# A graph network's first edge stage: copied columns for every third group instead of every fourth, and their addresses loaded at the end of the slot before

## The chip, the cores and the metric

The kernel runs on one core of a Trainium2 chip. The metric is device time in microseconds (us), the median of three executions. A core has five engines with instruction streams of their own: TensorE (PE; its weight loads are PEld), VectorE (DVE), ScalarE (ACT), GpSimd (POOL) and SyncE (SP). They wait for each other on semaphores. The stream of an engine is read by its sequencer, which loads registers, computes addresses and waits on semaphores itself, and hands compute instructions to the engine behind it. In the profile the sequencers' own instructions stand under DVEq, ACTq, SPq and so on, and are not counted as busy time.

## The reference, cut to what matters

There are 6250 nodes and 200,000 edges, sorted by their target, and 128 features. The first layer passes messages over the edges; the second is an attention over the same edges.

```
h = relu(layernorm(x))                              # 6250 x 128
# layer 0
msg_in = concat([h[src], h[dst], edge_attr])        # 200000 x 384
m = relu(msg_in @ msg_W1 + msg_b1) @ msg_W2 + msg_b2
agg = segment_sum(m, dst)
u = relu(concat([h, agg]) @ upd_W1 + upd_b1) @ upd_W2 + upd_b2
x = x + layer_norm(h + u) * gamma + beta
# layer 1: attention over src, dst, 4 heads of 32
h = relu(layernorm(x)); x = x + elu(gat(h, src, dst))
```

## The kernel before, in words

Edges are taken in 391 groups (`k.groups`) of `EG` = 512, four rows `J` of 128 edges each. Eight groups make a round (`U` = 8), one per slot of a ring of eight buffers; the whole program is written out without loops, one slot after another, on each engine.

The first layer's product with `msg_W1` is split. The part of the source node is made once per node, in a table `tab_a` in device memory, and row `src` of it is fetched for each edge: an indirect DMA for 128 edges, issued by POOL in `gather_sources`, four for a group. The edge attributes are read by SP's DMAs and multiplied on PE, and the target's part comes from a window of 32 nodes, `tab_b`. For group g:

- SP loads the attributes and the rows of `dst`, up to eight groups ahead, and the window.
- PE transposes the attributes (slot g), ACT copies them to SBUF (`m_attr_t`, slot g), and PE multiplies them in slot g+1 (`m_hp` counts that).
- DVE makes the masks `m_hot_t` and `m_hot` in slot g (`m_masks`), and in slot g+1 adds the gathered rows to PE's product (`m_pre`, counted by `m_sum`). For that it waits for the group's gathers.
- ACT applies relu (`m_hid`, slot g+1), PE sums over equal targets in slot g+2, DVE adds that to `acc` in slot g+3.
- Between these, each slot carries an eighth of the node work for one tile of 128 nodes (`act_tile`, `act_sources`, `dve_tile`, `pe_tile`).

POOL may run ahead: gather g waits for `m_sum` of group g-8, and its later rows for `m_agg`, `m_masks` and `m_hp` of groups g-10, g-6 and g-7 (the three `paces`).

One gather of some groups is replaced. Where `picked(k, g)` holds (every fourth group from 11 on, 95 of them), row 3 of the group isn't gathered. Its 128 node columns are copied out of `HT`, the transposed node features in SBUF, into `k.lone`, and PE multiplies them with `k.w1[:, 0, :]` itself. `fetch_picked` (SP) brings the 128 values of `src`, `placed` (ACT) turns them into byte addresses in `k.places` (the first 128 words of `gen_base` or `gen_win_id`, in turn), and `pick_columns` runs on DVE and ACT in four slots: it loads 16 addresses into 16 registers with one TENSOR_LOAD, then issues 16 copies of one column each, whose source address is a register. DVE's 16 and ACT's 16 lie behind each other in `k.places`: in slot i of four DVE takes words 32i to 32i+15 and ACT words 32i+16 to 32i+31. [...] 

The second edge stage (`edges_attention`) has the same device in `late_pick`, for every eighth group, which the change doesn't touch: in each slot DVE loads 6 registers from word 16i and ACT loads 10 from word 16i+6. `window_starts` loads the window positions of a round, 8 registers from a multiple of 8 words, 7 in the last round (groups 384 to 390).

Of the kernel before, what the change touches and what calls it, by code (L numbers as in the profile page):

```python
# [17 lines left out]
U8 = mybir.dt.uint8  # L18
# [3 lines left out]
P = 128  # L22
# [4 lines left out]
U = 8  # L27
# [3 lines left out]
LATE = 4  # L31
DEEP = 12
AHEAD = 6
V = 4
PICKED = P // V
BY_VECTOR = 16
LATE_PICKED = P // U
LATE_BY_VECTOR = 6
PIECE = 7
# [11 lines left out]
def after(eng, sem, count):  # L51

    if isinstance(count, int) and count <= 0:
        return
    eng.wait_ge(sem, count)
# [871 lines left out]
    return g % V == V - 1 and U <= g < k.groups - 1  # L927


def placed(nc, act, k, m, g):  # L930

    n, i = (g + SOONER + 1) // V, (g + SOONER + 1) % V
    if i or not picked(k, n * V + V - 1):
        return
    first = U // V
    act.wait_ge(m["m_ids"], 16 * (n - first + 1))
    after(act, m["m_picked_v"], (n - 1 - first) * V)
    after(act, m["m_picked_s"], (n - 1 - first) * V)
    act.activation(k.places[n % 2], k.ids[n % 2], ACT.Copy, scale=4.0, bias=float(k.ht_at)
                   ).then_inc(m["m_places"], 1)  # L940


def pick_columns(nc, eng, k, m, g, first, many, move, done):

    n, i = (g + SOONER) // V, (g + SOONER) % V
    if not picked(k, n * V + V - 1):
        return
    if i == 0:
        if n == U // V:
            eng.wait_ge(k.s_ht, k.n_ht)  # L950
        eng.wait_ge(m["m_places"], n - U // V + 1)
        after(eng, m["m_hp"], (n - 1) * V if n - 2 >= U // V else 0)
    first += i * PICKED
    _, places = nc.values_load_multi_w_load_instructions(
        k.places[n % 2][:, first:first + many], engines=[eng.engine], min_val=k.ht_at, max_val=k.ht_at + 4 * (k.N - 1),
        skip_runtime_bounds_check_because="src names rows of the node features, as the gathers take it")
    for q in range(many):
        last = move(k.lone[:, n % 2, first + q:first + q + 1].bitcast(U8),  # L958
                    k.HT[:].bitcast(U8)[:, bass.ds(places[q] - k.ht_at, 4)])
    last.then_inc(done, 1)  # L960


def fetch_picked(sp, k, m, src, n):

    g = n * V + V - 1
    if not picked(k, g):
        return
    if n - 2 >= U // V:
        sp.wait_ge(m["m_places"], n - 2 - U // V + 1)
    if n > U // V:  # L970
        sp.wait_ge(m["m_ids"], 16 * (n - U // V))
    sp.dma_start(k.ids[n % 2].rearrange("o (p a) -> o p a", a=1),
                 src[g * EG:(g + 1) * EG].rearrange("(o p j) -> o p j", o=1, j=J)[:, :, J - 1:J], allow_slow_non_contiguous=True
                 ).then_inc(m["m_ids"], 16)
# [102 lines left out]
def edges_mlp(nc, t, k, sems):  # L1077
# [4 lines left out]
    with ExitStack() as ctx:  # L1082
# [374 lines left out]
        def slot(rnd, u):  # L1457

            return (rnd, u) if u < U else (rnd + 1, u - U)
# [108 lines left out]
        def fast_sync(sp):  # L1568
            def body(rnd, slots, _):
                if isinstance(rnd, int) and rnd == 0:  # L1570
                    load_edges(sp, 0, 0)
                    store_early(sp, 0)
                    load_edges(sp, 1, 1)
                    early_stored(sp, 0)
                    sp.wait_ge(k.s_tops, k.n_tops)
                    load_targets(sp, 0, 0)
                    store_early(sp, 1)
                    load_edges(sp, 2, 2)
                    early_stored(sp, 1)
                    for u in range(1, U):  # L1580
                        load_targets(sp, u, u)
                        if u + 2 < U:
                            load_edges(sp, u + 2, u + 2)
                    sp.wait_ge(k.s_wtc, 1)
                    fetch_picked(sp, k, s, t["src"], U // V)
                    return
                for u in slots:
                    g = rnd * U + u
                    hold(sp, s["m_hp"], g + 1 - U)
                    if u % 2 == 0:  # L1590
                        hold(sp, s["m_masks"], g + 2 - U)
                    load_edges(sp, g, u)
                    if u == 0:
                        if not (isinstance(rnd, int) and rnd < 2):
                            sp_ahead(sp, rnd - 2)
                            hold(sp, s["n_bst"], 16 * (rnd - 2))
                    load_targets(sp, g, u)
                    if u % V == 2:
                        fetch_picked(sp, k, s, t["src"], (g + 2) // V)
                    if not (isinstance(rnd, int) and rnd < 4):  # L1600
                        if u == 2:
                            sp_left(sp, rnd - 4)
                        if u == 6:
                            sp_right(sp, rnd - 4)

            rounds(sp, k.groups, body, 0)
            nums = [one.num for one in k.early.all]
            assert sorted(nums) == list(range(min(nums), max(nums) + 1))
            sp.sem_clear(range(min(nums), max(nums) + 1))
            for b in range(NR - 4, alone):  # L1610
                sp_left(sp, b)
                sp_right(sp, b)
            sp_pair(sp)
            sp.wait_ge(s["n_bst"], 16 * (k.groups // U - 1))
            sp.wait_ge(s["n_lout"], 16 * (alone + 1))
            sp.wait_ge(s["n_rout"], 16 * (alone + 1))
# [19 lines left out]
        def fast_tensor(pe):  # L1636
# [13 lines left out]
            def body(rnd, slots, tail):  # L1650
                for u in slots:
# [6 lines left out]
                    if at := before(rnd, u, 1, tail):  # L1658
                        g, q = at[0] * U + at[1], at[1]
                        hold(pe, s["m_masks"], g + 1)  # L1660
                        hold(pe, s["m_attr"], g + 1)
                        if picked(k, g):
                            n = g // V % 2
                            pe.wait_ge(s["m_picked_v"], g + 1 - U)
                            pe.wait_ge(s["m_picked_s"], g + 1 - U)
                        for j in range(J):
                            e = slice(j * P, (j + 1) * P)
                            here = j == J - 1 and picked(k, g)
                            pe.matmul(p_hid[q % 2][:, e], lhsT=attr_t[q % 2][:, e], rhs=k.w1[:, 2, :],  # L1669
                                      start=True, stop=False)  # L1670
                            if here:
                                pe.matmul(p_hid[q % 2][:, e], lhsT=k.lone[:, n, :], rhs=k.w1[:, 0, :],
                                          start=False, stop=False)
                            last = pe.matmul(p_hid[q % 2][:, e], lhsT=hot_t[q % 2][0:3 * W, e], rhs=r.win[q][:],  # L1674
                                             start=False, stop=True)
                        last.then_inc(s["m_hp"], 1)
# [18 lines left out]
        def fast_scalar(act):  # L1695
# [7 lines left out]
            def body(rnd, slots, tail):  # L1703
                for u in slots:
                    act_tile(act, *slot(rnd, u))
                    if not tail:
                        g = rnd * U + u
                        after(act, s["m_attrp"], g + 1)
                        act.activation(attr_t[u % 2][:], p_attr[u % 2][:], ACT.Copy).then_inc(s["m_attr"], 1)  # L1709
                        placed(nc, act, k, s, g)  # L1710
                        pick_columns(nc, act, k, s, g, BY_VECTOR, PICKED - BY_VECTOR,
                                     lambda out, col: act.activation(out, col, ACT.Copy), s["m_picked_s"])  # L1712
                    act_sources(act, *slot(rnd, u))
                    rows(rnd, u, tail)

            rounds(act, k.groups, body, 2)
            for rnd, u in rest_slots(2):
                act_tile(act, rnd, u)
# [10 lines left out]
        def fast_vector(dve):  # L1729
            def body(rnd, slots, tail):  # L1730
                for u in slots:
                    if not tail:
                        g = rnd * U + u
                        hold(dve, r.s_in[u], n_in[u] * (rnd + 1))
                        dve.tensor_scalar(hot_t[u % 2][0:3 * W, :], r.row[u], k.win3_id[0:3 * W, bass.ds(g, 1)],
                                          None, ALU.is_equal)
# [2 lines left out]
                            scalar=k.base[:, bass.ds(g, 1)],  # L1739
                            in1=k.dst_t[:, bass.ds(g, 1), :].rearrange("p a j -> p (a j)").unsqueeze(2)  # L1740
                            .to_broadcast([P, J, W]), op0=ALU.add, op1=ALU.is_equal).then_inc(s["m_masks"], 1)
                        pick_columns(nc, dve, k, s, g, 0, BY_VECTOR, dve.tensor_copy, s["m_picked_v"])
                    if at := before(rnd, u, 1, tail):
                        g, q = at[0] * U + at[1], at[1]
                        dve.wait_ge(s["m_masks"], g + 1)
# [20 lines left out]
                                          ALU.add).then_inc(s["m_agg"], 1)  # L1766
                    if tail and u == tail:
                        dve_pair_ahead(dve)
                    dve_tile(dve, *slot(rnd, u))

            rounds(dve, k.groups, body, 3)
            for rnd, u in rest_slots(3):
                if u == 3:
# [900 lines left out]
```

## Time and profile before

| | us |
|---|---|
| median of three executions | 3847.66 (3846.76 to 3848.25) |
| the profiled execution: its span, first to last instruction | 3844.1 |
| busy: PE, DVE, ACT, POOL | 2932.3, 2991.9, 2702.5, 2862.8 |
| first edge stage, first to last gather | 49.15 to 1893.94 |
| second edge stage, first gather | 1912.98 |

The profile is one execution; the median of the shown runs is 3.6 us above its span. Busy time leaves out what sequencers do. "Idle before ... issue" is time in which an engine waited for nothing that the profile shows, which takes in its sequencer's own work.

### The profile page before, as it was taken

To read this page: it belongs to the slowest core of one execution; us is meant where nothing else is said; L and a number is where in the kernel's file an instruction comes from. 1 tells how busy PE (TensorE), PEld (TensorE's weight loads), DVE (VectorE), ACT (ScalarE), POOL (GpSimd) and SP (SyncE) were. 2 spreads that over 40 slices of the span, in tenths; PEclk is the share of its full clock that TensorE was granted. 3 is DMA by queue.
4 is the path that set the end of the run, shared out by engine and by line. 5 is a ranking of instruction groups with operands and counts; after the bars stand their busy time and mean duration, and the time that the engine had idled before them with its cause. 6 is when DMAs were issued, how large, how long until landed. Compare 5 with 4: busy or idle time off the path is not lost.

```text
span 3844.1 us, 84917 instructions
## 1 busy us (share of the span) xinstructions
PE 2932.3 (76%) x19349; PEld 2486.1 (65%) x19349; DVE 2991.9 (78%) x18185; ACT 2702.5 (70%) x13876; POOL 2862.8 (74%) x3038
## 2 busy tenths in 40 slices
PE   6788888888888888888767677767666767766776
PEld 5777788788777877787645555555555555555554
DVE  5677777777777777777568888888888888888887
ACT  4666666666666666666467777777777777777775
POOL 6777777777777777777677777777777777777775
PEclk8887877877888788878789999999999999999999
DMA  7455555555555555555343333333333333333332
GB/s 198 136 144 140 144 140 146 141 144 140 142 141 146 144 141 141 144 144 141 90 125 89 89 89 89 87 89 89 90 89 90 89 90 89 89 87 89 90 90 57
DMA packets 359405, 445.23 MB, mean 116 GB/s; under 512 B 169093, under 2 KB 215523, under 8 KB 358895
## 3 DMA queue, kind: packets, MB, share of 16 engines
q1 hardware_dynamic: 262911, 243.79, 21.7%
q0 software_dynamic: 95584, 195.75, 21.1%
q8 instruction: 160, 2.62, 0.3%
q14 instruction: 350, 2.87, 0.2%
q10 hardware_dynamic: 400, 0.20, 0.0%
HBM read 416.16 MB, written 23.28 MB: 114 GB/s over the span
## 4 chain that ended last, share of the span: by engine, by line
POOL 64%; issue 21%; PE 6%; DMA 4%; DVE 2%; ACT 2%; SPq 0%; DVEq 0%; ACTq 0%; POOLq 0%
POOL t_ring L1009 36%; POOL m_ring L997 28%; DMA m_ring<-tab_a,src_t 3%; PE bank L1669 2%; PE bank L1645 1%; PE bank L1656 1%; DVE m_pre L1752 1%; DMA tab_a<-m_pre 0%; DVE lone L958 0%; PE bank L1674 0%; ACT m_hid L1700 0%; ACT lone L1712 0%; DMA tab_x<-X 0%; SPq L2177 0%; DMA X<-in_x_dram 0%
## 5 line engine op out<-in xcount | busy, mean ns | idle before, releaser
L1009 POOL DMA_INDIRECT t_ring<-tab_l,src_t x1518 | 1440.4, 949 | 480.5 <-issue 462.0
L997 POOL DMA_INDIRECT m_ring<-tab_a,src_t x1469 | 1398.1, 952 | 459.5 <-issue 444.8
L1669 PE MATMUL bank<-w,m_attr_t 128*128 128x128 f32 x3128 | 702.0, 352 | 6.1 <-ACT m_attr_t L1709 5.2
L1712 ACT ACTIVATE lone<-HT 128x4 uint8 x6080 | 621.3, 190 | 69.5 <-issue 55.3
L1645 PE MATMUL bank<-m_hot,m_hid 128*128 128x32 f32 x3128 | 481.8, 302 | 229.4 <-ACT m_hid L1700 226.6
L1669 PEld LDWEIGHTS bank<-w,m_attr_t 128*128 128x128 f32 x3128 | 607.3, 241 | 47.4 <-DVE m_hot L1737 11.3
L1645 PEld LDWEIGHTS bank<-m_hot,m_hid 128*128 128x128 f32 x3128 | 450.9, 221 | 283.8 <-ACT m_hid L1700 275.9
L1752 DVE TENSOR_TENSOR m_pre<-bank,m_ring 128x512 f32<-128x512 f32 (+1 forms) x391 | 255.6, 654 | 411.8 <-DMA m_ring<-tab_a,src_t 328.0
L2434 PE MATMUL bank<-t_hot_t,t_win 96*128 96x512 bf16 x391 | 149.5, 382 | 556.1 <-DMA t_ring<-tab_l,src_t 489.6
L1700 ACT ACTIVATE m_hid<-m_pre 128x512 f32<-128x512 f32 x391 | 246.1, 629 | 426.7 <-DVE m_pre L1752 377.7
L958 DVE COPY lone<-HT 128x4 uint8 x6080 | 494.8, 195 | 62.6 <-issue 60.1
L2496 ACT ACTIVATE lone<-X 128x4 uint8 x3680 | 392.2, 190 | 187.8 <-issue 187.0
L2419 PE MATMUL bank<-t_zt,att_wn 128*128 128x512 f32 x782 | 449.0, 658 | 14.1 <-DVE t_zt L2597 14.1
L2411 PE MATMUL bank<-t_a_edge,t_ring 128*128 128x128 f32 x3128 | 442.9, 288 | 5.4 <-DVE t_cd L2591 5.4
L2434 PEld LDWEIGHTS bank<-t_hot_t,t_win 96*128 96x128 bf16 x391 | 37.7, 96 | 632.1 <-issue 499.0
L2411 PEld LDWEIGHTS bank<-t_a_edge,t_ring 128*128 128x128 f32 x3128 | 406.7, 203 | 7.0 <-DVE t_cd L2591 7.0
L1674 PE MATMUL bank<-m_win,m_hot_t 96*128 96x128 bf16 x1564 | 393.6, 252 | 0.0
L2426 PEld LDWEIGHTS bank<-ident,t_a_row 128*128 128x128 f32 x1564 | 201.5, 145 | 220.3 <-issue 164.3
L2469 ACT ACTIVATE t_z<-bank 128x512 f32<-128x512 f32 x391 | 231.1, 591 | 131.1 <-PE bank L2437 127.8
L907 DVE COPY lone<-X 128x4 uint8 x2208 | 218.2, 206 | 134.3 <-issue 132.4
L1656 PE MATMUL bank<-ident,m_ring 128*128 128x128 f32 x1564 | 297.7, 324 | 11.3 <-DMA m_win<-tab_b 11.3
L2576 DVE TENSOR_TENSOR t_new<-bank,t_shrink 32x32 f32<-32x32 f32 x1564 | 289.8, 185 | 16.5 <-issue 0.3
(267 smaller groups left out, 6110.1 us busy)
## 6 DMA issues: line engine op xcount, KB each, us to landing
m_ring<-in_edge_attr_dram SPq DMA_DIRECT2D x390, 256.0 KB
t_rows<-dst_rows SPq DMA_DIRECT2D x196, 256.0 KB
m_rows<-dst_rows SPq DMA_DIRECT2D x196, 192.0 KB
t_ring<-tab_l,src_t POOLq DMA_INDIRECT x1518
m_ring<-tab_a,src_t POOLq DMA_INDIRECT x1469
m_win<-tab_b SPq DMA_DIRECT2D x391, 24.0 KB
t_win<-tab_r SPq DMA_DIRECT2D x391, 24.0 KB
tab_b<-n_b SPq DMA_DIRECT2D x47, 96.0 KB
```

The costliest lines, as they stand in the source:

```text
L958: last = move(k.lone[:, n % 2, first + q:first + q + 1].bitcast(U8), k.HT[:].bitcast(U8)[:, bass.ds(places[q] - k.ht_at, 4)])
L997: pool.indirect_dma_start(out=r.got[u][0:rows, j, :], out_offset=None, in_=k.tab_a, in_offset=bass.IndirectOffsetOnAxis(ap=k.src_t[0:rows, ...
L1009: pool.indirect_dma_start(out=r.got[u][0:rows, j, :], out_offset=None, in_=k.tab_l, in_offset=bass.IndirectOffsetOnAxis(ap=k.src_t[0:rows, ...
L1645: pe.matmul(p_agg[q % 2][:, 0:W], lhsT=hid[q % 2][:, j, 0:P], rhs=hot[q % 4][:, j, :], start=(j == 0), stop=(j == J - 1))
L1656: last = pe.transpose(p_attr[u % 2][:, j * P:(j + 1) * P], attr[u][:, j, :], k.ident[:])
L1669: pe.matmul(p_hid[q % 2][:, e], lhsT=attr_t[q % 2][:, e], rhs=k.w1[:, 2, :], start=True, stop=False)
L1674: last = pe.matmul(p_hid[q % 2][:, e], lhsT=hot_t[q % 2][0:3 * W, e], rhs=r.win[q][:], start=False, stop=True)
L1712: lambda out, col: act.activation(out, col, ACT.Copy), s["m_picked_s"])
L1752: last = dve.tensor_tensor(pre[q % 2][:, 0:some], p_hid[q % 2][:, 0:some], r.got[q].rearrange("p j d -> p (j d)")[:, 0:some], ALU.add)
L2411: pe.matmul(p_nd[q % 2][:, 0:P], lhsT=r.got[g % r.deep][:, j, :], rhs=a_edge[q % 2][:, j, :], start=(j == 0), stop=(j == J - 1))
L2419: pe.matmul(p_e[q % 2][:], lhsT=k.att_wn[:], rhs=zt[q % 2][:], start=True, stop=True).then_inc(s["t_ep"], 1)
L2496: lambda out, col: act.activation(out, col, ACT.Copy), s["t_pick_s"])
```

## The change

Every third group is picked, from group 8 on: 8, 11, ..., 389, 128 groups. The 128 columns of a picked group are now copied in three slots, as 43, 43 and 42, of which DVE takes 22, 21 and 21 and ACT 21, 22 and 21. So in the three slots DVE's loads start at words 0, 43 and 86 of `k.places` and ACT's at words 22, 64 and 107.

`pick_columns` is cut in two. `pick_load` waits and loads the registers; it now stands at the end of the slot before: on DVE behind the addition to `acc` and ahead of `dve_tile`, on ACT behind relu (`rows`). `pick_move` issues the copies where `pick_columns` stood. The counts of the waits are fitted to the new period.

```
-V = 4
-PICKED = P // V
-BY_VECTOR = 16
+V = 3
+PICKS = (43, 43, 42)
+BY_VECTOR = (22, 21, 21)
...
+FIRST = -(-(U + 1 - V) // V)
...
-def pick_columns(nc, eng, k, m, g, first, many, move, done):
+def pick_load(nc, eng, k, m, g, by_vector):
 
     n, i = (g + SOONER) // V, (g + SOONER) % V
     if not picked(k, n * V + V - 1):
-        return
+        return None
     if i == 0:
-        if n == U // V:
+        if n == FIRST:
             eng.wait_ge(k.s_ht, k.n_ht)
-        eng.wait_ge(m["m_places"], n - U // V + 1)
-        after(eng, m["m_hp"], (n - 1) * V if n - 2 >= U // V else 0)
-    first += i * PICKED
+        eng.wait_ge(m["m_places"], n - FIRST + 1)
+        after(eng, m["m_hp"], (n - 1) * V if n - 2 >= FIRST else 0)
+    first = sum(PICKS[:i]) + (0 if by_vector else BY_VECTOR[i])
+    many = BY_VECTOR[i] if by_vector else PICKS[i] - BY_VECTOR[i]
     _, places = nc.values_load_multi_w_load_instructions(
         k.places[n % 2][:, first:first + many], engines=[eng.engine], min_val=k.ht_at, max_val=k.ht_at + 4 * (k.N - 1),
         skip_runtime_bounds_check_because="src names rows of the node features, as the gathers take it")
-    for q in range(many):
+    return n, first, places
+
+
+def pick_move(k, loaded, move, done):
+
+    if loaded is None:
+        return
+    n, first, places = loaded
+    for q, place in enumerate(places):
         last = move(k.lone[:, n % 2, first + q:first + q + 1].bitcast(U8),
-                    k.HT[:].bitcast(U8)[:, bass.ds(places[q] - k.ht_at, 4)])
+                    k.HT[:].bitcast(U8)[:, bass.ds(place - k.ht_at, 4)])
     last.then_inc(done, 1)
...
-                    if u % V == 2:
+                    if (g + 2) % V == 0:
                         fetch_picked(sp, k, s, t["src"], (g + 2) // V)
...
-                            pe.wait_ge(s["m_picked_v"], g + 1 - U)
-                            pe.wait_ge(s["m_picked_s"], g + 1 - U)
+                            pe.wait_ge(s["m_picked_v"], (g // V - FIRST + 1) * V)
+                            pe.wait_ge(s["m_picked_s"], (g // V - FIRST + 1) * V)
...
# ACT, in each slot
-                        placed(nc, act, k, s, g)
-                        pick_columns(nc, act, k, s, g, BY_VECTOR, PICKED - BY_VECTOR,
-                                     lambda out, col: act.activation(out, col, ACT.Copy), s["m_picked_s"])
+                        placed(act, k, s, g)
+                        pick_move(k, loaded.get(g), lambda out, col: act.activation(out, col, ACT.Copy), s["m_picked_s"])
                     act_sources(act, *slot(rnd, u))
                     rows(rnd, u, tail)
-
+                    if not tail and g + 1 < k.groups:
+                        loaded[g + 1] = pick_load(nc, act, k, s, g + 1, False)
...
# DVE, in each slot
-                        pick_columns(nc, dve, k, s, g, 0, BY_VECTOR, dve.tensor_copy, s["m_picked_v"])
+                        pick_move(k, loaded.get(g), dve.tensor_copy, s["m_picked_v"])
...
+                    if not tail and g_now + 1 < k.groups:
+                        loaded[g_now + 1] = pick_load(nc, dve, k, s, g_now + 1, True)
                     dve_tile(dve, *slot(rnd, u))
```

DVE before, a slot in the middle of the first edge stage: masks, register load, copies, the sum with the gathered rows (`m_pre`), the addition to `acc`, and one instruction of the node tile (L1383).

```order
L1735 TENSOR_SCALAR m_hot_t<-m_rows,win_id 96x512
L1737 SCALAR_TENSOR_TENSOR m_hot<-iota_w,base,dst_t 128x128
L954 TENSOR_LOAD gen_win_id
L958 COPY lone<-HT 128x4 x16
L1747 TENSOR_REDUCE m_hot_n<-m_hot 128x32
L1752 TENSOR_TENSOR m_pre<-bank,m_ring 128x512
L1764 ISA
L1764 TENSOR_TENSOR acc<-acc,bank 128x2x32
L1385 TENSOR_SCALAR acc<-ones 128x2x128
```

DVE with the change, a slot in the same stage:

```order
L1750 TENSOR_SCALAR m_hot_t<-m_rows,win_id 96x512
L1752 SCALAR_TENSOR_TENSOR m_hot<-iota_w,base,dst_t 128x128
L969 COPY lone<-HT 128x4 x21
L1762 TENSOR_REDUCE m_hot_n<-m_hot 128x32
L1767 TENSOR_TENSOR m_pre<-bank,m_ring 128x512
L1779 ISA
L1779 TENSOR_TENSOR acc<-acc,bank 128x2x32
L957 TENSOR_LOAD gen_win_id
L1391 TENSOR_TENSOR n_tiles<-n_tiles,n_b 128x128
```

The load has gone from between the masks and the copies to behind the addition to `acc`, and it brings in the registers of the next slot's copies.

ACT before, one slot: the node tile's instruction, the attributes' copy, register load, copies, relu.

```order
L1367 ACTIVATE n_tiles<-bank 128x128
L1709 ACTIVATE m_attr_t<-bank 128x512
L954 TENSOR_LOAD gen_base
L1712 ACTIVATE lone<-HT 128x4 x16
L1700 ACTIVATE m_hid<-m_pre 128x4x128
```

ACT with the change, one slot and the start of the next:

```order
L1721 ACTIVATE m_attr_t<-bank 128x512
L941 ACTIVATE gen_win_id<-wr 1x128
L1723 ACTIVATE lone<-HT 128x4 x21
L1712 ACTIVATE m_hid<-m_pre 128x4x128
L957 TENSOR_LOAD gen_win_id
L1368 ACTIVATE n_sd<-n_mv,eps 128x1
```

On ACT too the load stands behind the slot's last large instruction (relu), and ahead of the next slot's tile work and attributes' copy.

## Rows read from the trace of the kernel before

**Rows 1.** Windows of the trace: start and end us, length, busy time by engine.
```profile
400.00:1800.00 1400.00, 1185.96 (x8262) 1103.32 (x8261) 1030.99 (x7093) 942.49 (x5903) 1060.24 (x1115) 0.80 0.52 143
2000.00:2200.00 200.00, 141.82 (x879) 107.03 (x878) 170.77 (x947) 154.65 (x679) 151.24 (x161) 0.96 0.36 89
```

**Rows 2.** The page's groups of instructions: the gathers of both edge stages.
```profile
L1009 POOL DMA_INDIRECT t_ring<-tab_l,src_t x1518 | 1440.4, 949 | 480.5 <-issue 462.0
L997 POOL DMA_INDIRECT m_ring<-tab_a,src_t x1469 | 1398.1, 952 | 459.5 <-issue 444.8
```

**Rows 3.** Timeline of POOL: start us, us; first and last gathers of the first stage.
```profile
49.15 1.46 POOL L997 DMA_INDIRECT m_ring<-tab_a,src_t  x1 [11.93 <-issue]
...
1893.94 0.90 POOL L997 DMA_INDIRECT m_ring<-tab_a,src_t  x1 [0.30 <-issue]
1912.98 1.13 POOL L1009 DMA_INDIRECT t_ring<-tab_l,src_t  x1 [18.15 <-DMA tab_l<-m_attr_t]
```

**Rows 4.** Waits, 400 to 1800 us: total us, times, longest.
```profile
POOL m_ring L997 <- issue: 327.7, 1075, 0.3
ACT m_hid L1700 <- DVE m_pre L1752: 271.7, 200, 4.4
DVE m_pre L1752 <- DMA m_ring<-tab_a,src_t: 239.7, 150, 4.4
DVE lone L958 <- issue: 47.8, 154, 0.7
```

**Rows 5.** Groups by line and shape, 400 to 1800 us: DVE, then ACT.
```profile
L958 DVE COPY lone<-HT 128x4 uint8 x4752 | 386.5, 195 | 49.5 <-issue 47.8
L1747 DVE TENSOR_REDUCE m_hot_n<-m_hot 128x32 bf16<-128x128 f32 x297 | 106.9, 360 | 0.0
L1752 DVE TENSOR_TENSOR m_pre<-bank,m_ring 128x384 f32<-128x384 f32 x74 | 40.5, 548 | 26.6 <-PE bank L1674 15.0 <-DMA m_ring<-tab_a,src_t 11.5
L1755 DVE COPY m_pre<-bank 128x128 f32<-128x128 f32 x74 | 20.4, 276 | 0.0
...
L1712 ACT ACTIVATE lone<-HT 128x4 uint8 x4752 | 485.7, 190 | 54.5 <-issue 44.6 <-PE bank L1674 5.1
L1700 ACT ACTIVATE m_hid<-m_pre 128x512 f32<-128x512 f32 x298 | 187.5, 629 | 308.6 <-DVE m_pre L1752 271.7 <-DVE m_pre L1755 33.2 <-issue 3.1
```

**Rows 6.** Timeline of DVE, parts of two slots: start us, us.
```profile
1008.88 0.21 DVE L1764 TENSOR_TENSOR acc<-acc,bank 128x64 f32 x1
...
1009.98 0.34 DVE L1737 SCALAR_TENSOR_TENSOR m_hot<-iota_w,base,dst_t 128x128 f32<-128x128 f32 x1
1010.24 1.30 DVE L958 COPY lone<-HT 128x4 uint8 x16
...
1011.73 0.67 DVE L1752 TENSOR_TENSOR m_pre<-bank,m_ring 128x512 f32<-128x512 f32 x1
1012.33 0.22 DVE L1764 TENSOR_TENSOR acc<-acc,bank 128x64 f32 x1
...
1013.86 0.34 DVE L1737 SCALAR_TENSOR_TENSOR m_hot<-iota_w,base,dst_t 128x128 f32<-128x128 f32 x1
1014.49 1.32 DVE L958 COPY lone<-HT 128x4 uint8 x16 [0.28 <-issue]
```

**Rows 7.** Line 954, register loads, 1008 to 1018 us: ns min/median/max, first and last start.
```profile
L954 DVEq TENSOR_LOAD <-gen_win_id x2: 1096/1101/1106, 1008.6 to 1013.3; - x2
```

**Rows 8.** The same of the whole trace: lines 954 (16 registers) and 903 (6, 10).
```profile
L954 DVEq TENSOR_LOAD <-gen_base x192: 1095/1099/1385, 79.8 to 1863.1; - x192
L954 ACTq TENSOR_LOAD <-gen_base x192: 1004/1019/1367, 80.5 to 1864.7; - x192
...
L903 ACTq TENSOR_LOAD <-gen_base x184: 2156/2177/2316, 1970.3 to 3712.0; - x184
L903 DVEq TENSOR_LOAD <-gen_base x184: 809/815/941, 1971.9 to 3713.5; - x184
```

**Rows 9.** Line 858: 8 registers (2000 to 3700 us), 7 registers (1870 to 1900 us).
```profile
L858 DVEq TENSOR_LOAD <-base_i x43: 599/603/609, 2029.5 to 3661.8; - x43
...
L858 DVEq TENSOR_LOAD <-base_i x1: 1060/1060/1060, 1877.7 to 1877.7; - x1
```

More of the change, by code:

```diff
@@ L927, in picked, with placed @@
     return g % V == V - 1 and U <= g < k.groups - 1
-def placed(nc, act, k, m, g):
+FIRST = -(-(U + 1 - V) // V)
+def placed(act, k, m, g):
     n, i = (g + SOONER + 1) // V, (g + SOONER + 1) % V
@@ L934, in placed @@
         return
[L935 to L938, printed above, removed]
+    act.wait_ge(m["m_ids"], 16 * (n - FIRST + 1))
+    after(act, m["m_picked_v"], (n - 1 - FIRST) * V)
+    after(act, m["m_picked_s"], (n - 1 - FIRST) * V)
     act.activation(k.places[n % 2], k.ids[n % 2], ACT.Copy, scale=4.0, bias=float(k.ht_at)
                    ).then_inc(m["m_places"], 1)
-def pick_columns(nc, eng, k, m, g, first, many, move, done):
+def pick_load(nc, eng, k, m, g, by_vector):
     n, i = (g + SOONER) // V, (g + SOONER) % V
     if not picked(k, n * V + V - 1):
-        return
+        return None
     if i == 0:
-        if n == U // V:
+        if n == FIRST:
             eng.wait_ge(k.s_ht, k.n_ht)
-        eng.wait_ge(m["m_places"], n - U // V + 1)
-        after(eng, m["m_hp"], (n - 1) * V if n - 2 >= U // V else 0)
-    first += i * PICKED
+        eng.wait_ge(m["m_places"], n - FIRST + 1)
+        after(eng, m["m_hp"], (n - 1) * V if n - 2 >= FIRST else 0)
+    first = sum(PICKS[:i]) + (0 if by_vector else BY_VECTOR[i])
+    many = BY_VECTOR[i] if by_vector else PICKS[i] - BY_VECTOR[i]
     _, places = nc.values_load_multi_w_load_instructions(
@@ L967, in fetch_picked @@
         return
[L968 to L971, printed above, removed]
+    if n - 2 >= FIRST:
+        sp.wait_ge(m["m_places"], n - 2 - FIRST + 1)
+    if n > FIRST:
+        sp.wait_ge(m["m_ids"], 16 * (n - FIRST))
     sp.dma_start(k.ids[n % 2].rearrange("o (p a) -> o p a", a=1),
@@ L1584, in body @@
                     sp.wait_ge(k.s_wtc, 1)
-                    fetch_picked(sp, k, s, t["src"], U // V)
+                    for n in range(FIRST, (U + 1) // V + 1):
+                        fetch_picked(sp, k, s, t["src"], n)
                     return
@@ L1705, in body @@
                     act_tile(act, *slot(rnd, u))
+                    g = rnd * U + u
                     if not tail:
-                        g = rnd * U + u
                         after(act, s["m_attrp"], g + 1)
                         act.activation(attr_t[u % 2][:], p_attr[u % 2][:], ACT.Copy).then_inc(s["m_attr"], 1)
-                        placed(nc, act, k, s, g)
-                        pick_columns(nc, act, k, s, g, BY_VECTOR, PICKED - BY_VECTOR,
-                                     lambda out, col: act.activation(out, col, ACT.Copy), s["m_picked_s"])
+                        placed(act, k, s, g)
+                        pick_move(k, loaded.get(g), lambda out, col: act.activation(out, col, ACT.Copy), s["m_picked_s"])
                     act_sources(act, *slot(rnd, u))
                     rows(rnd, u, tail)
+                    if not tail and g + 1 < k.groups:
+                        loaded[g + 1] = pick_load(nc, act, k, s, g + 1, False)
+            loaded = {}
             rounds(act, k.groups, body, 2)
@@ L1731, in body @@
                 for u in slots:
+                    g_now = rnd * U + u
                     if not tail:
-                        g = rnd * U + u
+                        g = g_now
                         hold(dve, r.s_in[u], n_in[u] * (rnd + 1))
@@ L1768, in body @@
                         dve_pair_ahead(dve)
+                    if not tail and g_now + 1 < k.groups:
+                        loaded[g_now + 1] = pick_load(nc, dve, k, s, g_now + 1, True)
                     dve_tile(dve, *slot(rnd, u))
+            loaded = {}
             rounds(dve, k.groups, body, 3)
```

## The prediction, made before the changed kernel ran

> **What bounds the kernel now.** I read the windows first, then the gathers, then who waits, and last the sequencers' own rows. In the windows no engine is full in the first edge stage: of 1400 us DVE is busy 1031, ACT 942, POOL 1060 [rows 1]. Busy time misleads here. A gather takes 0.952 us and POOL then stands 0.31 us before the next (459.5 us over 1469 gathers), all but a little of it put down to issue [rows 2]. POOL's longest wait in the stage is 0.3 us [rows 4], so nothing holds it: it issues from 49.15 to 1893.94 us without a stop [rows 3], (1893.94 - 49.15)/1468 = 1.257 us a gather. The others follow it: DVE waits 240 us for gathered rows and ACT 272 us for DVE [rows 4]. A group has 1469/391 = 3.757 gathers, so a slot lasts 4.72 us. The second stage is another 1518 gathers at the same pace [rows 2], and the change leaves it alone. It starts 19 us after the last gather of the first [rows 3], and I keep that distance.
>
> **The gathers.** 128 groups are picked instead of 95: 33 gathers less, 33 x 1.257 = 41.5 us, if POOL stays the slowest. A slot would then last 3.673 x 1.257 = 4.62 us.
>
> **What the engines have to do in a slot.** DVE is busy 1030.99/1400 x 4.72 = 3.48 us. A copy costs it 386.5/4752 = 0.081 us, since they overlap [rows 5]. A slot has 21.33 of them instead of 16: +0.43 us. The split form of `m_pre` (0.548 + 0.276 us against the whole one's 0.67 [rows 5, 6]) comes 33 times more: +0.01. That makes 3.92 us. ACT is busy 942.49/1400 x 4.72 = 3.18 us and its copy costs 485.7/4752 = 0.102 us: +0.55, 3.72 us. Both fit into 4.62 us. PE's extra product is on 33 slots of 391, and PE waits elsewhere. SP sends 33 more fetches of addresses in front of its loads, and waits there for a `placed` of six groups back. Its loads run up to eight slots ahead, and I cost that at nothing; it would cost if it delayed a load by more than that lead.
>
> **The register loads.** Here I leave the engines' busy time. A TENSOR_LOAD holds the sequencer, and the engine goes on only with what it already has. The row on DVE's loads shows both: the one at 1008.6 us runs 1.1 us while DVE still has `acc` (1008.88) up to the mask at 1009.98 to work off, and the copies follow with no gap; the one at 1013.3 ends 1014.4, and the copies start at 1014.49, 0.28 us late [rows 6, 7]. So 1.10 us costs little now: 47.8 us over 297 slots [rows 4], 0.16 us each.
>
> The price of a load depends on how many words it has and where they start. On DVE 8 registers take 0.603 us, but 7 take 1.060 [rows 9], and 6 take 0.815; 16 take 1.099 [rows 8]. From 8 to 16 is 0.062 us a register. From 6 to 7, with one more left over beyond four, is 0.245: a register that isn't one of a whole, aligned four costs about 0.23 us. ACT has the case that decides: 16 registers from an aligned word take 1.019 us, 10 registers from word 16i+6, 8 bytes past a multiple of 16, take 2.177 us [rows 8]. Had the load gone over to fours from word 16i+8 on, it would have taken 2 x 0.22 + 8 x 0.062, about 1.0. It took 0.218 us for each of the ten. The change loads 21 registers from words 43 and 86 on DVE and from 22 and 107 on ACT, none a multiple of four. Only DVE's word 0 and ACT's word 64 are.
>
> - DVE, slots 2 and 3 of three: 21 x 0.235 = 4.9 us. Slot 1: twenty aligned, 1.10 + 4 x 0.062 = 1.35, and two single, 0.47: 1.8 us.
> - ACT, slots 1 and 3: 21 x 0.218 = 4.6 us; slot 2: 1.02 + 4 x 0.06 + 2 x 0.22 = 1.7 us.
> - Bounds for the 21: below, the 0.062 a register of an aligned load, 1.1 + 5 x 0.062 = 1.4 us; above, 0.26 each, 5.5 us (7 registers at 1.060 after four at 0.27). I take the value of the nearest row, ACT's unaligned ten.
>
> Lastly the cover. The load now stands behind the addition to `acc`. Handed over and not yet done are at least `m_pre` and `acc`, 0.67 + 0.16 = 0.83 us [rows 6]. At most there are also the reduction (about 0.3 of its 0.36 us [rows 5]) and some five copies, about 1.5 us: in the rows six DVE instructions were waiting when the load of 1008.6 began [rows 6, 7]. I take 1.15. Behind the load wait the node tile, the masks, for which POOL and PE wait, and the copies.
>
> **The sum.** DVE, three slots: 3 x 3.92 = 11.8 us of work, 1.8 - 1.15 = 0.65 in the open, twice 4.9 - 1.15 = 3.75: 19.9 us, 6.64 us a slot. ACT: 3 x 3.72 = 11.2, with a cover of about 1 (relu 0.63 [rows 5] and some copies) 3.6 + 0.7 + 3.6: 19.1 us, 6.4 a slot, so it follows DVE. Both are over POOL's 4.62, which now waits. 384 slots carry copies: 384 x (6.64 - 4.72) = 737 us. The profiled span goes from 3844.1 to 4581 us; the median stood 3.6 above it: 4585 us. With a cover of 1.5 it is 6.29 us a slot and 4455; with 0.83, 6.96 and 4711; with that and 5.5 us a load it is 7.36, 4866. The gain on the gathers is in none of these, since POOL no longer sets the pace. If PE or ACT and DVE also wait for each other in a slot, that comes on top; a DVE result is used by ACT in the same slot and comes back over PE two slots later, 13 us, so I add nothing.
>
> [...]
>
> **The rivals.**
>
> *All loads at one price a register.* If an aligned start is no help beyond 16 registers, DVE's first slot has a load of 22 x 0.218 = 4.8 us in place of 1.8: three slots take 11.8 + 3.65 + 7.5 = 22.9 us, 7.6 a slot, +1120 us, 4970. Against it: 8 and 16 registers cost 0.062 each [rows 8, 9].
>
> *An unaligned start costs a fixed extra.* ACT's ten could be 1.0 us and a fee of 1.15. Then the 21 take 1.4 + 1.15, say 2.7 us: 11.8 + 0.65 + 2 x 1.55 = 15.6, 5.2 a slot, +184 us, 4030. For it: nothing shows an unaligned load of another length. Against it: 2.177 is ten times what one leftover register costs.
>
> *The sequencer runs further ahead.* If much more than 1.5 us of work is queued, only the sequencer's own time counts: loads 11.6 us, 64 copies at 0.081, 5.2, and some 0.5 us a slot for the rest, 18.3 in three slots, 6.1 a slot, +530, 4380.
>
> *The other side: not slower.* ACT's 2.177 us could belong to the second stage and not to the alignment, and 21 registers take 1.4 to 1.8 us wherever they start. Exposed are then at most 0.3 to 0.6 us a slot on DVE, and when DVE falls behind it doesn't wait for gathers and the load is covered by copies: 4.2 to 4.5 us a slot, under 4.62. POOL keeps the pace, and the time is 3847.7 - 41.5, plus 3 us for gathers that a third more copies lengthen: 3809. What decides is the exposed time of a load: over 4.72 - 3.92 = 0.8 us a slot DVE is slower than the kernel is now. Against it: seven registers cost 1.060 us in the first stage as well [rows 9], so the price of a leftover register doesn't belong to the second.
>
> **How the numbers follow.** The main case, 4440 to 4800 us, has 0.72 and sets the forecast, 4585. The longer run-ahead and the fixed fee have 0.12 together (4000 to 4440), one price a register or engines that also wait for each other 0.07 (above 4800), the benign case 0.08 (about 3809), anything near the old time 0.01. A range from 4200 to 4850 leaves out the benign case, most of the fixed fee and the highest. About 0.2% (8 us) is what a measurement of this kernel tells from no change: faster 0.08, same 0.01, slower 0.91.
>
> **What would show it.** The rows of the new load line: on DVE medians near 1.8 us for a third of the loads and 4.9 for two thirds, on ACT near 1.7 and 4.6. POOL's gathers come in bursts with waits for DVE's `m_pre` or masks; its busy share of the first stage falls to 11 x 0.95 us in 19.9, a half. The longest idle time of DVE stands before the tile's instructions or the masks, put down to issue. The stage lasts some 2580 us; the second keeps its 1.257 us a gather. I am wrong if the 21 registers take under 2 us: then POOL still issues every 1.257 us and the time is near 3809.

## The result, and the profile after

The changed kernel takes 4590.35 us, median of four executions (4587.43 to 4595.82); the kernel before took 3847.43 (3846.76 to 3848.25). The ratio is 1.1931, 95% interval [1.1915, 1.1948]. The forecast was 4585. The profiled execution has a span of 4587.3 us, 743 more than before.

Windows of the changed kernel, in the columns of [rows 1]: start and end, length, busy time of PE, PE's weight loads, DVE, ACT and POOL, the granted clock of TensorE, DMA share, GB/s. The first lies in the first edge stage, the second in the second.

```profile
400.00:2400.00 2000.00, 1566.62 (x8353) 1431.62 (x8354) 1135.17 (x8774) 1080.63 (x7589) 1045.23 (x1099) 0.61 0.36 100
2700.00:2900.00 200.00, 142.11 (x869) 107.30 (x868) 170.67 (x938) 153.09 (x660) 151.24 (x161) 0.95 0.33 89
```

The second stage reads as in [rows 1], gather for gather. In the first, 1099 gathers are 299 groups, since a group now has 1436/391 = 3.673: a slot lasts 2000/299 = 6.68 us, where it was 4.72. No engine is full. DVE is busy 3.80 us of a slot, ACT 3.61, POOL 52%. PE's busy time in a slot rises from 4.0 to 5.2 us for nearly the same products, with its granted clock at 0.61 where it was 0.80 [rows 1]; that is still less than a slot.

The page's groups of the changed kernel, against [rows 2 and 5]: count, busy us and mean ns, idle us before it.

```profile
L1008 POOL DMA_INDIRECT m_ring<-tab_a,src_t x1436 | 1366.5, 952 | 1202.5 <-DVE m_hot L1752 651.4
L1020 POOL DMA_INDIRECT t_ring<-tab_l,src_t x1518 | 1438.7, 948 | 514.3 <-issue 463.4
```

A gather costs what it did. What is new is the 1202.5 us that POOL stands still before those of the first stage, where it was 459.5, and more than half of it is put down to DVE's mask.

The new load line, whole trace: duration in ns, lowest/median/highest, first and last start. It answers to [rows 8].

```profile
L957 ACTq TENSOR_LOAD <-gen_base x192: 1684/4530/4914, 72.8 to 2599.3; - x192
L957 DVEq TENSOR_LOAD <-gen_base x192: 1821/4710/5000, 73.0 to 2597.9; - x192
...
L957 DVEq TENSOR_LOAD <-gen_win_id x192: 1822/4711/5285, 90.1 to 2619.3; - x192
L957 ACTq TENSOR_LOAD <-gen_win_id x192: 1692/4493/4772, 91.2 to 2620.6; - x192
```

The lowest is the load that starts at word 0 or 64, the median one of the two that don't: 4.71 us for 21 registers on DVE, 0.224 each.

Waits of the changed kernel, 400 to 2400 us: total us, times, longest. It answers to [rows 4].

```profile
POOL m_ring L1008 <- DVE m_hot L1752: 536.2, 227, 3.9
POOL m_ring L1008 <- issue: 196.9, 634, 1.0
POOL m_ring L1008 <- DVE m_pre L1767: 173.9, 127, 3.0
PE bank L1681 <- ACT m_attr_t L1721: 155.0, 87, 3.5
...
DVE n_tiles L1418 <- issue: 119.0, 37, 4.4
DVE n_tiles L1401 <- issue: 115.7, 38, 4.2
DVE n_tiles L1405 <- issue: 114.2, 37, 4.7
...
DVE n_b L1394 <- issue: 98.0, 38, 3.8
DVE n_tiles L1391 <- issue: 93.7, 38, 3.7
...
DVE n_rs L1443 <- issue: 92.1, 37, 3.8
DVE acc L1396 <- issue: 90.2, 37, 3.4
DVE n_rs L1428 <- issue: 89.1, 37, 3.8
```

Eight rows of DVE read alike, each with 37 or 38 waits: they are the first instruction of the node tile in each of the eight slots of a round, the one directly behind the load. One mechanism is spread over eight lines here, and none of them stands at the top; their sum, 812.0 us or 2.72 us a slot, is the largest wait of this stretch. DVE's wait for gathered rows, 239.7 us in [rows 4], is gone from the view: the rows are there before DVE is.

DVE's timeline, one load started at 1503.8 us (1.945 us long) and one at 1508.8 (4.727 us). It answers to [rows 6].

```profile
1504.32 0.20 DVE L1779 TENSOR_TENSOR acc<-acc,bank 128x64 f32 x1
1505.80 0.29 DVE L1418 TENSOR_TENSOR n_tiles<-bank,ub_bc 128x128 f32<-128x128 f32 x1 [1.28 <-issue]
...
1507.21 0.34 DVE L1752 SCALAR_TENSOR_TENSOR m_hot<-iota_w,base,dst_t 128x128 f32<-128x128 f32 x1
1507.47 1.68 DVE L969 COPY lone<-HT 128x4 uint8 x22
1509.07 0.35 DVE L1762 TENSOR_REDUCE m_hot_n<-m_hot 128x32 bf16<-128x128 f32 x1
1509.35 0.67 DVE L1767 TENSOR_TENSOR m_pre<-bank,m_ring 128x512 f32<-128x512 f32 x1
1509.94 0.20 DVE L1779 TENSOR_TENSOR acc<-acc,bank 128x64 f32 x1
1513.55 0.17 DVE L1428 RECIPROCAL n_rs<-n_sd 128x1 f32<-128x1 f32 x1 [3.41 <-issue]
```

The second load begins while DVE still has the last copies, the reduction, `m_pre` and `acc` to do, until 1510.14. That is its cover, 1.34 us. It ends at 1508.8 + 4.73 = 1513.53, and the next instruction starts at 1513.55: 3.41 us lie open. POOL, in the same stretch, stands 3.44 us, for the mask that DVE can only make after the tile:

```profile
1511.56 0.94 POOL L1008 DMA_INDIRECT m_ring<-tab_a,src_t  x1 [0.30 <-issue]
1515.94 0.94 POOL L1008 DMA_INDIRECT m_ring<-tab_a,src_t  x1 [3.44 <-DVE m_hot L1752]
...
2605.17 0.90 POOL L1008 DMA_INDIRECT m_ring<-tab_a,src_t  x1 [0.30 <-issue]
2656.66 0.95 POOL L1020 DMA_INDIRECT t_ring<-tab_l,src_t  x1 [50.59 <-DMA tab_l<-m_attr_t]
```

The last two lines are the end of the stage, against [rows 3]. The last gather comes at 2605 us, and the second stage starts 51 us later, where it was 19.

The chain that ended last, by engine, of the changed kernel:

```profile
POOL 30%; issue 30%; DVE 20%; ACT 7%; PE 6%; ACTq 3%; DVEq 1%; DMA 1%; SPq 0%; POOLq 0%
```

POOL's 30% are the second stage; the first is mostly issue and DVE. Only 4% stand under ACTq and DVEq, the sequencers whose loads are the cause: most of a load is booked as issue.

### The profile page after: what moved, and what is told of

It is laid out like the page before. It is cut to its first block, busy times and chain, and to the rows that moved or that the text cites. A ratio compares the mean times of both kernels' runs of the same rounds, so it can differ in the third digit from the quotient of the medians.

```text
span 4587.3 us, 89512 instructions
## 1 busy us (share of the span) xinstructions
PE 3407.5 (74%) x19415; PEld 2895.3 (63%) x19415; DVE 3123.4 (68%) x20330; ACT 2874.1 (63%) x16021; POOL 2829.6 (62%) x3005
## 4 chain that ended last, share of the span: by engine, by line
POOL 30%; issue 30%; DVE 20%; ACT 7%; PE 6%; ACTq 3%; DVEq 1%; DMA 1%; SPq 0%; POOLq 0%
POOL t_ring L1020 30%; DVE lone L969 7%; ACT lone L1723 4%; ACTq L957 3%; DVE m_pre L1767 3%; PE bank L1681 2%; DVE m_hot_t L1750 1%; DVE m_hot L1752 1%; DVEq L957 1%; DVE m_hot_n L1762 1%; PE bank L1668 1%; ACT m_hid L1712 1%; ACT m_attr_t L1721 1%; PE bank L1316 1%; DVE acc L1779 0%
## 5 line engine op out<-in xcount | busy, mean ns | idle before, releaser
L1008 POOL DMA_INDIRECT m_ring<-tab_a,src_t x1436 | 1366.5, 952 | 1202.5 <-DVE m_hot L1752 651.4
L1681 PE MATMUL bank<-w,m_attr_t 128*128 128x128 f32 x3128 | 915.4, 430 | 217.0 <-ACT m_attr_t L1721 206.7
L1681 PEld LDWEIGHTS bank<-w,m_attr_t 128*128 128x128 f32 x3128 | 771.5, 303 | 323.0 <-issue 195.2
L1723 ACT ACTIVATE lone<-HT 128x4 uint8 x8192 | 816.2, 191 | 0.0
L1657 PE MATMUL bank<-m_hot,m_hid 128*128 128x32 f32 x3128 | 602.0, 348 | 43.6 <-ACT m_hid L1712 43.1
L1657 PEld LDWEIGHTS bank<-m_hot,m_hid 128*128 128x128 f32 x3128 | 578.9, 276 | 84.6 <-ACT m_hid L1712 71.2
L969 DVE COPY lone<-HT 128x4 uint8 x8192 | 630.1, 187 | 0.0
L1686 PE MATMUL bank<-m_win,m_hot_t 96*128 96x128 bf16 x1564 | 455.6, 291 | 0.0
L1721 ACT ACTIVATE m_attr_t<-bank 128x512 f32<-128x512 f32 x391 | 228.9, 585 | 290.5 <-issue 195.3
L1668 PE MATMUL bank<-ident,m_ring 128*128 128x128 f32 x1564 | 369.2, 383 | 11.0 <-DMA m_win<-tab_b 11.0
```

The source lines that it names most:

```text
L1008: pool.indirect_dma_start(out=r.got[u][0:rows, j, :], out_offset=None, in_=k.tab_a, in_offset=bass.IndirectOffsetOnAxis(ap=k.src_t[0:rows, ...
L1657: pe.matmul(p_agg[q % 2][:, 0:W], lhsT=hid[q % 2][:, j, 0:P], rhs=hot[q % 4][:, j, :], start=(j == 0), stop=(j == J - 1))
L1668: last = pe.transpose(p_attr[u % 2][:, j * P:(j + 1) * P], attr[u][:, j, :], k.ident[:])
L1723: pick_move(k, loaded.get(g), lambda out, col: act.activation(out, col, ACT.Copy), s["m_picked_s"])
```

## The experiments

The alignment theory is that of the forecast: the loss is the price of register loads that don't start at a multiple of four words, less what covers them. Rival A: it is the place of the load, at the slot's end. Rival B: it is the third more copies. Rival C: the price of a load goes with its number of registers or belongs to something else. Each ratio is to runs of the kernel before on the same chip; those had medians of 3845.7 to 3845.9 us.

**Aligned shares.** Still 128 groups, still at the slot's end, but every share starts and ends at a multiple of four:

```
-PICKS = (43, 43, 42)
-BY_VECTOR = (22, 21, 21)
+PICKS = (44, 44, 40)
+BY_VECTOR = (24, 20, 20)
```

> The changed kernel with its 128 columns cut as 44, 44, 40, of which DVE takes 24, 20, 20 and ACT 20, 24, 20: every register load starts at a multiple of four words and has a multiple of four registers; place and number of the loads, copies and gathers are as in the changed kernel. Alignment theory: 24 registers take about 1.6 us on DVE and 20 about 1.35 (0.062 each), ACT 1.5 and 1.25; exposed are at most 0.2 to 0.5 us, DVE needs some 4.2 us a slot, POOL paces again at 1.257 us a gather, 33 gathers fewer: 3806 to 3812 us. Rival A, the place behind the addition to acc is what costs: the loads stay exposed and the time is above 4100. Rival B, a third more copies is what costs DVE and ACT: DVE stays at 6.6 us a slot, about 4590.

Measured: 3815.65 us (3813.49 to 3818.12), ratio 0.9922 [0.9908, 0.9935]. Its loads, its window and its gathers:

```profile
L957 ACTq TENSOR_LOAD <-gen_base x192: 1237/1326/1677, 73.0 to 1829.2; - x192
L957 DVEq TENSOR_LOAD <-gen_base x192: 1345/1354/1981, 73.1 to 1828.0; - x192
```

```profile
400.00:1800.00 1400.00, 1240.94 (x8424) 1151.25 (x8425) 1162.53 (x8872) 1088.95 (x7642) 1061.97 (x1110) 0.78 0.52 144
```

```profile
L1008 POOL DMA_INDIRECT m_ring<-tab_a,src_t x1436 | 1376.6, 959 | 449.0 <-issue 420.7
```

Twenty registers take 1.35 us instead of 4.71 for 21, and the kernel is 0.8% faster than before. The loads still stand at the slot's end and there are as many copies as in the changed kernel, so neither the place (rival A) nor the copies (rival B) make the loss by themselves. The time lies above the 3806 to 3812 expected, by about what its gathers are longer, 0.959 us instead of 0.952: (0.959 - 0.952) x 1436 = 10 us. POOL issues without a hold again; its longest wait from 400 to 1800 us is 0.3 us. But little is left over. In the page's chain the gathers of the first stage have 5% of the span, where they had 28% before, and DVE 16% where it had 2%: the engines that use the rows are now almost as slow as POOL.

**Only the loads rounded out.** The changed kernel with its own shares; each load starts at the multiple of four below and takes 24 registers, of which the copies use their 20 to 22:

```
+    start = first // 4 * 4
-        k.places[n % 2][:, first:first + many], ...
+        k.places[n % 2][:, start:start + 24], ...
-    return n, first, places
+    return n, first, places[first - start:first - start + many]
```

> The changed kernel as it is (43, 43, 42 columns; 22, 21, 21 and 21, 22, 21), only that each load starts at the multiple of four words below its first address and always brings in 24 registers, of which two or three stay unused. Alignment theory: 24 registers take 1.6 us on DVE and 1.5 on ACT, and the time falls from 4590 to 3810 to 3825. Rival (the cut of the columns or the waits of the new period): it stays above 4100.

```profile
L958 ACTq TENSOR_LOAD <-gen_base x192: 1486/1498/1964, 73.3 to 1845.3; - x192
L958 DVEq TENSOR_LOAD <-gen_base x192: 1596/1604/2041, 73.4 to 1844.1; - x192
```

Measured: 3827.84 us (3826.9 to 3836.34), ratio 0.9961 [0.9947, 0.9974]. Two or three registers more, and the load is three times shorter. Copies, shares, places and waits are those of the changed kernel, so 4590.35 - 3827.84 = 763 us are the start and length of the loads and nothing else. This is the run that carries the alignment theory. It is 12 us slower than the aligned shares; its gathers take 0.968 us, and (0.968 - 0.959) x 1436 = 13 us.

**The kernel before with its addresses one word further.** Nothing of the change but the misalignment: 16 registers as before, from word 16i + 1.

```
+k.near = [w[0:1, 1:P + 1].bitcast(I32) for w in (k.gen_base, k.gen_win_id)]
```

(`placed` and `pick_columns` take `k.near` for `k.places`.)

> The kernel before (every fourth group, 16 registers a load, loads between masks and copies) with one difference: the 128 addresses of the first stage lie one word further on, so that each load starts at word 16i+1. Alignment theory, at the 0.224 and 0.215 us a register that the changed kernel's 21 showed: 3.6 to 3.75 us a load on DVE and 3.4 on ACT instead of 1.10 and 1.02; DVE needs 3.48 + 0.16 + 2.6 = 6.2 us a slot instead of POOL's 4.72, +570 us: 4350 to 4480. Rival (only the greater number of registers and copies makes the loads slow): loads stay at 1.1 us, 3847.

```profile
L955 DVEq TENSOR_LOAD <-gen_base x192: 3601/3610/3957, 80.0 to 2294.8; - x192
L955 ACTq TENSOR_LOAD <-gen_base x192: 3407/3446/3873, 80.7 to 2298.7; - x192
```

```profile
ACT lone L1713 <- issue: 557.0, 239, 3.1
DVE lone L959 <- issue: 536.4, 244, 3.2
```

Measured: 4267.9 us (4263.64 to 4272.15), ratio 1.1097 [1.108, 1.1114], less than expected. The price was as expected, 3.61 us in place of 1.10 [rows 8], 0.226 us a register; the cover was under-sized. 536.4/244 = 2.2 us of each load lie open, so 1.4 us are covered, not 0.9. With 897 gathers in 1400 us a slot takes 5.86 us. The number of registers is that of the kernel before, so rival C is refuted. A one-word shift of the addresses costs this kernel 11%.

**The changed kernel's loads back in their old place**, between the masks or the attribute copy and the copies of columns (the `loaded[g + 1] = pick_load(...)` at the slot's end goes, on both engines):

```
-pick_move(k, loaded.get(g), ...)
+pick_move(k, pick_load(nc, dve, k, s, g, True), ...)
```

> The changed kernel (43, 43, 42 columns, unaligned loads) with the register loads put back between the masks and the copies on DVE and between the attributes' copy and the copies on ACT. Alignment theory: loads keep 1.8 and 4.7 us (ACT 1.7 and 4.5); the cover is there the masks and what is left of the tile, 0.6 to 1.5 us, as large as behind acc: 4500 to 4750. Rival A (the place is what costs): about 3809.

Measured: 4530.69 us (4529.04 to 4536.32), ratio 1.1783 [1.1765, 1.1801], with loads as long (DVE 4.708 us). The place at the slot's end (rival A) has 60 us of the 743; the unaligned loads have the rest. With aligned shares the same old place takes 3844.64 us, in the next kernel.

**Aligned shares with the loads in the old place:**

> Aligned loads (44, 44, 40 columns) in the place of the kernel before, between masks and copies. Alignment theory: POOL paces, 3806 to 3812 us, the same as with the aligned loads at the slot's end, so the place is worth nothing either way. Rival A: also fast here, but not with the loads at the slot's end. Rival B: slow in both.

Measured: 3844.64 us (3832.89 to 3852.48, eleven executions), ratio 0.9991 [0.998, 1.0002]. This is a miss: I had held that a load of 1.3 us is covered wherever it stands. Here the gain of the 33 gathers is gone, and the place is worth 29 us, in the other direction than with the long loads. The profile has 3847.7 us against 3811.5 with the loads at the end:

```profile
L1008 POOL DMA_INDIRECT m_ring<-tab_a,src_t x1436 | 1383.6, 963 | 459.7 <-issue 417.7
```

```profile
1878.95 0.90 POOL L1008 DMA_INDIRECT m_ring<-tab_a,src_t  x1 [0.30 <-issue]
1915.93 1.13 POOL L1020 DMA_INDIRECT t_ring<-tab_l,src_t  x1 [36.08 <-DMA tab_l<-m_attr_t]
```

Longer gathers make 7.0 us (1383.6 - 1376.6), POOL's idle time before them 10.7 (459.7 - 449.0), and the distance to the second stage 18.9 (36.08 here, 17.20 there): 36.6 of 36.2. Over half is at the stage's end. The gathers run ahead of their users by up to eight groups. When the last one starts, seven of DVE's 391 sums `m_pre` are still to start here, and one with the loads at the end. The waits, 400 to 1800 us, first here, then with the loads at the end:

```profile
DVE m_pre L1765 <- PE bank L1686: 161.6, 67, 4.7
...
ACT lone L1723 <- issue: 131.6, 238, 1.2
...
ACT m_attr_t L1721 <- PE bank L1668: 107.0, 79, 2.8
DVE lone L969 <- issue: 101.1, 163, 1.3
```

```profile
DVE m_pre L1767 <- PE bank L1686: 66.5, 44, 3.7
ACT m_attr_t L1721 <- PE bank L1668: 53.8, 49, 2.5
```

Both engines' copies start late by their loads, and DVE and ACT then wait longer for PE. The next two kernels tell which engine's load it is.

**Aligned, only DVE's load at the end, and only ACT's.** In the first ACT's load is back in the middle, in the second DVE's (the edit of above, on one engine).

> Aligned loads (44, 44, 40 columns); DVE's load at the end of the slot, ACT's between the attributes' copy and the copies. With both at the end the time was 3815.7 us, with both in the middle 3844.6. If DVE's place makes the difference: about 3816. If ACT's does: about 3845. If each does half: 3830.

> Aligned loads (44, 44, 40 columns); ACT's load at the end of the slot, DVE's between masks and copies. If ACT's place makes the difference: about 3816. If DVE's does: about 3845. If each does half: 3830.

Measured: with DVE's at the end 3840.78 us (3825.12 to 3852.16), ratio 0.9972 [0.9956, 0.9989], the gap at the stage's end 34.4 us; with ACT's at the end 3815.76 us (3812.98 to 3819.65), ratio 0.9921 [0.9906, 0.9936], the gap 17.2 us. So it is ACT's load that has to leave the middle, and DVE's may stand in either place: in the second kernel DVE's copies are still late by 109.5 us of issue (179 waits), and that costs nothing. PE's wait for relu doesn't tell the two apart: 116.7 us in the first and 117.6 in the second, 400 to 1800 us. What does is PE's wait for the copy of a node tile that ACT makes directly behind its columns in one slot of eight, and DVE's for PE. First the kernel with DVE's load at the end, then that with ACT's:

```profile
DVE m_pre L1765 <- PE bank L1686: 109.5, 66, 3.8
...
PE bank L1316 <- ACT n_tiles L1385: 69.5, 36, 2.9
```

```profile
DVE m_pre L1767 <- PE bank L1686: 73.7, 48, 3.0
...
PE bank L1316 <- ACT n_tiles L1385: 46.8, 33, 3.2
```

That the delay goes this way, from ACT's columns over the tile to PE and DVE, rests on these waits and wasn't isolated.

**Four slots, aligned, loads at the end:** the changed code with the shares of before.

```
+V = 4
+PICKS = (32, 32, 32, 32)
+BY_VECTOR = (16, 16, 16, 16)
```

> Only the second part of the change: every fourth group and 16 aligned registers a load, as before, but each load at the end of the slot before. Alignment theory: loads take 1.10 us, at most 0.3 us exposed, DVE 3.6 to 3.9 us a slot under POOL's 4.72: 3845 to 3850, no change. Rival A: slower than the kernel before, above 3900.

Measured: 3849.42 us (3846.21 to 3851.12), ratio 1.0007 [0.9998, 1.0017]. Loads of 1.02 and 1.10 us move nothing in either place.

**The second stage's unaligned load.** From the kernel with ACT's load at the end, `LATE_BY_VECTOR = 8`: ACT loads 8 registers from word 16i+8 instead of 10 from 16i+6.

> Aligned loads (44, 44, 40 columns), ACT's load at the slot's end and DVE's in the middle, and in the second stage 8 and 8 registers instead of 6 and 10, so that ACT's load starts at word 16i+8. Alignment theory: ACT's late load falls from 2.18 us to 0.5 to 0.6, DVE's from 0.81 to 0.60; POOL paces the second stage, so the time stays at 3812 to 3818. Rival (the 2.18 us belong to the second stage): ACT's load takes 1.7 us or more.

```profile
L903 ACTq TENSOR_LOAD <-gen_base x184: 536/547/566, 1939.4 to 3681.3; - x184
L903 DVEq TENSOR_LOAD <-gen_base x184: 593/597/725, 1941.0 to 3682.7; - x184
```

Measured: 3815.24 us (3811.9 to 3822.97), ratio 0.9922 [0.9909, 0.9936]. The load falls from 2.177 us [rows 8] to 0.547, so its price belonged to its start, not to its stage. The time stays: POOL sets the pace there with a gather every 1.25 us (1278 in the 1600 us from 2000 to 3600), and the 2.2 us were covered.

**DVE's and ACT's share of the copies, in the kernel before:** `BY_VECTOR = 8` and `BY_VECTOR = 24` in place of 16. Asked is whether copies on DVE lengthen POOL's gathers.

> The kernel before with 8 of the 32 columns of a slot copied by DVE and 24 by ACT; all loads aligned. If DVE's copies lengthen POOL's gathers (0.952 us mean before, 0.959 to 0.968 where DVE copies a third more): mean 0.947 to 0.949 and 5 to 8 us less. If they don't: 0.952 and 3846.

> The kernel before with 24 of the 32 columns copied by DVE and 8 by ACT; all loads aligned. If DVE's copies lengthen gathers: mean 0.957 to 0.965 us, 6 to 18 us more. If not: 0.952 and 3846.

Measured: 8 on DVE 3844.34 us (3839.74 to 3845.8), ratio 0.9994 [0.9985, 1.0004], gathers 0.951 us; 24 on DVE 3865.34 us (3863.31 to 3869.34), ratio 1.0054 [1.0039, 1.007]:

```profile
L997 POOL DMA_INDIRECT m_ring<-tab_a,src_t x1469 | 1418.5, 966 | 459.1 <-issue 429.3
```

Eight more on DVE lengthen a gather by 0.014 us, (1418.5 - 1398.1) = 20 us, the whole loss, with POOL's idle time as before. The edit moves registers from ACT's loads to DVE's along with the copies, so the two aren't told apart. Eight fewer save only 0.001 us: that expectation was missed.

## Why the prediction was right, step by step

- *POOL's pace of 1.257 us and a gain of 41.5 us if it stays the slowest.* In the changed kernel it doesn't. The aligned shares show the term: 1436 gathers, from the first to that at 1861.43 us, at 1.263 us each. 30 us of gain are left of 38 (41.5 less the 3 that I gave for longer gathers); the lengthening was 10 us. It was mis-sized, and without weight for the forecast.
- *DVE busy 3.92 us a slot, ACT 3.72.* 3.80 and 3.61. A copy costs 491.3/6396 = 0.077 us on DVE in the same stretch, not 0.081: 16 in a row take 1.30 us [rows 6] and 22 take 1.68 in the timeline above, 0.063 for each further one.
- *Loads of 4.9, 4.9 and 1.8 us on DVE, 4.6, 4.6 and 1.7 on ACT.* 4.71 and 1.82; 4.5 and 1.69. The step that carried the forecast, that ACT's ten unaligned registers [rows 8] give the price of all, held: 0.224 us a register on DVE, 0.215 on ACT.
- *Cover 1.15 us.* The mean load is (1.82 + 2 x 4.71)/3 = 3.75 us, and 2.72 of it lie open in a slot: 1.03. The single one above had 1.34.
- *6.64 us a slot.* 6.68: 3.80 of work, 2.72 of open load and 40.1/299 = 0.13 of waits for PE add up to 6.65. That DVE, ACT and PE don't add waits to each other was nearly right; ACT has open loads of its own beside these. The chain of the changed kernel from 400 to 2400 us passes 24 times over one of them, 5.5% of the stretch, so ACT is close behind DVE and I did not see that.
- *The forecast, 4585 against 4590.* The mechanism held, but that the number is only 5 us off is partly luck. The work was put 0.12 us a slot too high (3.92, not 3.80) and the mean load 0.12 too high (3.87, not 3.75); the cover was put 0.12 too high and PE's 0.13 left out. Each of these is 46 to 50 us over 384 slots, and they cancel.
- *The stage 2580 us, the distance to the second kept at 19.* The stage took 2557 and the distance is 51 us: two errors, -25 and +32. They are one. I let the users' pace hold for the gathers from their first to their last, but POOL runs eight groups ahead early in the stage, with its first hold at 178 us, and is as far ahead at the end: 383 of DVE's 391 sums `m_pre` have started when the last gather does. The last sum starts 36 us after that gather, at 2641.2 us, where it was 2.4 us in the kernel before, and that makes the greater distance. The second stage waits for the users, not for POOL, so the sum over 384 slots was right and only its split was not.
- *The rivals.* One price a register: refuted, 20 aligned take 1.35 us. A fixed fee: refuted by three unaligned lengths at one price, 10 at 2.177, 16 at 3.45 and 21 at 4.5 us on ACT, 0.22 each. A longer run-ahead: the cover was 1.03 us. Not slower: its mechanism (POOL keeps the pace, a time of 3809) is close to what the kernel does once its loads are aligned, 3815.65; its premise on ACT's ten registers fell with the second stage's run.

## What to carry to other kernels

When a change moves how work is divided, look at what the new division does to the start address and the count of each sequencer's register load: kept at multiples of four words, twenty registers cost 1.35 us here on DVE; 21 from another start cost 4.5 to 4.7. The start weighs most: 22 registers from an aligned word take 1.82 us, 0.47 more than twenty, since only the two left over are dear. A load is free only up to what its engine has queued, here 1.0 to 1.4 us, and it delays all that stands behind it, so its place is worth a run on each engine apart. A wait that shows up behind a load is spread over as many lines as there are instructions that may follow it: add them up before ranking.

## What the runs showed of the hardware beyond that

- Register loads from an aligned start on DVE: 8 in 0.603, 16 in 1.10, 20 in 1.35, 24 in 1.60 us; on ACT 0.547, 1.02, 1.24 (the shortest) and 1.49. That is 0.06 us for each further one. Rounding out to unused words is cheaper than a load of the exact number in the smallest case where both were seen: 8 in 0.603 us, 7 in 1.060 [rows 9].
- A larger share of the copies and their registers on DVE lengthens POOL's gathers a little (0.951, 0.952 and 0.966 us with 8, 16 and 24 of 32 on DVE). The size isn't settled. With DVE's share as it is in the other kernels of three slots the mean was 0.958 to 0.968 us, but 0.952 in the changed kernel, where POOL often waits. Single steps move it as well, each seen in one profile: the loads' place 0.952 to 0.956 us with four slots, DVE's load alone 0.959 to 0.964 with aligned shares, the rounding out 0.959 to 0.968. What in these steps lengthens a gather is open.
- The two kernels of aligned shares with ACT's load in the middle scatter more than the rest (3833 to 3852 and 3825 to 3852 us, against some 5 to 11 us elsewhere). Why is open.
